# Loads of the three repeated fields moved from ACT to POOL, first chunks of W moved from SP to ACT

**Trace summary.** How to read it: one execution, slowest core, us unless ns; L and a number is a source line. 1 busy time by engine, 2 the same in 40 slices (tenths; PEclk the granted TensorE clock), 3 DMA queues, 4 the chain that set the end, 5 groups by cost and what they waited for, 6 DMA issues and landing times.

```text
span 806.9 us, 9348 instructions
## 1 busy us (share of the span) xinstructions
PE 768.1 (95%) x3312; PEld 623.2 (77%) x3312; DVE 693.0 (86%) x586; ACT 160.4 (20%) x405; POOL 271.4 (34%) x390
## 2 busy tenths in 40 slices
PE   6999999999999997999999888999999999999994
PEld 4888887888788885888776666888888888888883
DVE  3999999999989876898788767999999899899894
ACT  4322222121221220121122211222112112212200
POOL 6643334234432432232233322333133223223310
PEclk9999999999999998999999999999999999999998
DMA  8999999999999999999999999999999999999998
GB/s 343 428 429 427 428 429 426 427 426 424 422 426 425 425 425 429 423 427 428 428 411 414 418 414 397 405 408 426 425 386 428 427 422 428 429 430 426 405 417 318
DMA packets 46750, 336.43 MB, mean 417 GB/s; under 512 B 5616, under 2 KB 5616, under 8 KB 29808
## 3 DMA queue, kind: packets, MB, share of 16 engines
q1 hardware_dynamic: 33120, 299.65, 88.4%
q10 hardware_dynamic: 11088, 28.84, 9.2%
q0 software_dynamic: 2496, 7.34, 2.3%
HBM read 46.40 MB, written 289.41 MB: 416 GB/s over the span
## 4 chain that ended last, share of the span: by engine, by line
PE 76%; DMA 17%; DVE 4%; issue 1%; POOL 1%; ACT 0%; DVEq 0%
PE prod_ps L332 26%; PE prod_ps L333 25%; PE prod_ps L334 25%; DMA out_dram<-pages 17%; DVE pages L437 3%; DVE x_lo L404 1%; DMA pages<-x_dram 0%; POOL w_lo L273 0%; ACT x_hi L372 0%; POOL x_lo L281 0%; DVE pages L442 0%; DVEq L182 0%; ACT w_hi L359 0%; DVEq L441 0%
## 5 line engine op out<-in xcount | busy, mean ns | idle before, releaser
L437 DVE TENSOR_TENSOR pages<-prod_ps,pages 128x1024 f32<-128x1024 f32 x550 | 651.6, 1218 | 74.6 <-DMA out_dram<-pages 45.0
L332 PE MATMUL prod_ps<-x_hi,w_hi 128*128 128x512 f32 x1104 | 436.4, 395 | 28.1 <-DVE pages L437 12.6
L333 PE MATMUL prod_ps<-x_lo,w_hi 128*128 128x512 f32 x1104 | 433.1, 392 | 0.0
L334 PE MATMUL prod_ps<-x_hi,w_lo 128*128 128x512 f32 x1104 | 432.9, 392 | 0.0
L273 POOL TENSOR_TENSOR w_lo<-w_sb,w_hi 128x128 fp32r<-128x128 f32 x276 | 130.5, 474 | 483.1 <-ACT w_hi L359 483.0
L332 PEld LDWEIGHTS prod_ps<-x_hi,w_hi 128*128 128x128 f32 x1104 | 208.9, 189 | 86.8 <-issue 18.6
L334 PEld LDWEIGHTS prod_ps<-x_hi,w_lo 128*128 128x128 f32 x1104 | 209.2, 190 | 44.2
L333 PEld LDWEIGHTS prod_ps<-x_lo,w_hi 128*128 128x128 f32 x1104 | 209.2, 190 | 41.6
L359 ACT CAST w_hi<-w_sb 128x128 fp32r<-128x128 f32 x276 | 82.0, 299 | 594.4 <-PE prod_ps L334 591.3
L281 POOL TENSOR_TENSOR x_lo<-pages,x_hi 128x512 fp32r<-128x512 f32 x96 | 133.0, 1388 | 28.1 <-ACT x_hi L372 24.8
L372 ACT CAST x_hi<-pages 128x512 fp32r<-128x512 f32 x128 | 79.3, 622 | 27.3 <-PE prod_ps L334 15.1
## 6 DMA issues: line engine op xcount, KB each, us to landing
out_dram<-pages SPq DMA_DIRECT2D x113, 2048.0 KB, 16.8
out_dram<-pages SPq DMA_DIRECT2D x98, 512.0 KB, 11.3
w_sb<-w_dram ACTq DMA_DIRECT2D x66, 256.0 KB, 10.4
pages<-x_dram ACTq DMA_DIRECT2D x11, 1024.0 KB, 11.1
pages<-x_dram SPq DMA_DIRECT2D x8, 1024.0 KB, 15.4
pages<-x_dram POOLq DMA_DIRECT2D x6, 1008.0 KB, 19.3
pages<-x_dram SPq DMA_DIRECT2D x4, 256.0 KB, 4.1
out_dram<-pages SPq DMA_DIRECT2D x4, 256.0 KB, 7.4
```

The lines of the kernel that those rows point to most:

```text
L332: nc.tensor.matmul(prods[:, cols(b)], hi[:], x_hi[g % X_SLOTS][:], start=True, stop=False)
L333: nc.tensor.matmul(prods[:, cols(b)], hi[:], x_lo[g % X_SLOTS][:], start=False, stop=False)
L334: nc.tensor.matmul(prods[:, cols(b)], lo[:], x_hi[g % X_SLOTS][:], start=False, stop=True).then_inc(prod_ready, 1)
L437: nc.vector.tensor_tensor(page[k][:, half], prod_ps[q % 2][:, half], src[:, half], ALU.mult).then_inc(piece_done, 1)
```

**Old kernel.**

| | us |
| --- | --- |
| median of 3 runs | 810.15 |
| lowest and highest | 808.28, 810.4 |
| profiled execution, own time | 808.79 |
| span of the profiled execution | 806.9 |
| TensorE (PE) busy | 768.1 (95%) |
| VectorE (DVE) busy | 693.0 (86%) |
| POOL busy | 271.4 (34%) |
| ACT busy | 160.4 (20%) |

**Task.**

```python
F = x.shape[1]                       # x: (2048, 24, 128), W: (276, 128, 128)
pairs = np.array(list(itertools.combinations(range(F), 2)), dtype=np.int32)
pi, pj = (pairs[:, 0], pairs[:, 1])
xi = x[:, pi, :]
xj = x[:, pj, :]
p = jnp.einsum('bpe,pef->bpf', xi, W) * xj
```

**Patch.** The second load of fields 2, 1 and 0 is issued by POOL, as those of fields 15 to 9 already are: partitions 0 to 125 in one DMA and the last two in another, with the same limit on a row of the DMA (`POOL_ROW`). It takes its page 11 pairs ahead of the row's first pair instead of 7 (POOL issues it 3 pairs after that), and its landing has semaphores of its own. At the start ACT issues the first three chunks of W before its first rounding, and SP issues only fields.

```diff
--- before.py
+++ after.py
@@ -35,6 +35,8 @@
 POOL_FIELDS = (15, 14, 13, 12, 11, 10, 9)
 POOL_FIRST_PART, POOL_PART = 108, 126
 POOL_ROW = 4096
+
+X_AHEAD_AGAIN = 11
 
 POOL_BEHIND = 3
 
@@ -82,7 +84,7 @@
         loads[0] += [(fields - 2, 1), (fields - 3, 1), (fields - 1, 1)]
         known = set(loads[0])
         for r, (i, _, nth) in enumerate(rows):
-            ahead = X_AHEAD_EARLY if r < EARLY - 1 + TWICE else X_AHEAD_POOL if i in POOL_FIELDS else X_AHEAD
+            ahead = X_AHEAD_EARLY if r < EARLY - 1 + TWICE else X_AHEAD_AGAIN if nth == 2 else X_AHEAD_POOL if i in POOL_FIELDS else X_AHEAD
             if (i, nth) not in known:
                 loads[max(0, self.first[r] - ahead)].append((i, nth))
                 known.add((i, nth))
@@ -161,10 +163,10 @@
 
     def loaded(self, f, nth):
 
-        return 16 * (nth - (f == self.rows[0][0]) + (f in POOL_FIELDS))
+        return 16 * (1 - (f == self.rows[0][0]) + self.by_pool(f, nth))
 
     def by_pool(self, f, nth):
-        return f in POOL_FIELDS and nth == 1
+        return f in POOL_FIELDS or nth == 2
 
 
 def pair_products_kernel(nc, x, w, out):
@@ -197,6 +199,7 @@
 
         x_first = [sem(f"x_first{b}") for b in range(NB)]
         x_loaded = [sem(f"x_loaded{f}") for f in range(F)]
+        x_again = [sem(f"x_again{f}") for f in range(TWICE)]
         w_loaded = [sem(f"w_loaded{k}") for k in range(W_SLOTS)]
         w_hi_ready = sem("w_hi_ready")
         w_split = sem("w_split")
@@ -215,16 +218,16 @@
         def cols(b):
             return slice(b * BLOCK, (b + 1) * BLOCK)
 
+        def landed(f, nth):
+
+            return x_again[f] if nth == 2 else x_loaded[f]
+
         def sent(part, k):
 
             return couple_sent[k // 2] if part == COUPLE else (low_sent if part == LOW else high_sent)[k]
 
         @block.sync
         def _(sp):
-            def load_w(c):
-                sp.dma_start(w_sb[c % W_SLOTS][:], w[:, c * W_CHUNK:(c + 1) * W_CHUNK, :]).then_inc(
-                    w_loaded[c % W_SLOTS], 16)
-
             def load_x(f, nth):
                 sp.dma_start(page[plan.field_page[f, nth]], x[f]).then_inc(x_loaded[f], 16)
 
@@ -233,11 +236,7 @@
             k = plan.field_page[first, 1]
             for b in range(NB):
                 sp.dma_start(page[k][:, cols(b)], x[first, :, cols(b)]).then_inc(x_first[b], 16)
-                if b == 0:
-                    load_w(0)
-            for c, (f, nth) in enumerate(plan.loads[0][1:], 1):
-                if c < W_SLOTS:
-                    load_w(c)
+            for f, nth in plan.loads[0][1:]:
                 load_x(f, nth)
 
             for q in range(PAIRS):
@@ -290,7 +289,7 @@
                     pool.wait_ge(piece_done, HALVES * plan.load_freed[f, nth])
                 cut = POOL_FIRST_PART if f == POOL_FIELDS[0] else POOL_PART
                 for rows in (slice(0, cut), slice(cut, P)):
-                    pool.dma_start(page[k][rows], x[f, rows], max_dma_last_dim=POOL_ROW).then_inc(x_loaded[f], 16)
+                    pool.dma_start(page[k][rows], x[f, rows], max_dma_last_dim=POOL_ROW).then_inc(landed(f, nth), 16)
 
             split_x(0, 0)
             for q in range(SPLIT_SLOTS - 1):
@@ -337,7 +336,8 @@
         @block.scalar
         def _(act):
             def load_w(c):
-                act.wait_ge(w_split, W_CHUNK * (c - W_SLOTS + 1))
+                if c >= W_SLOTS:
+                    act.wait_ge(w_split, W_CHUNK * (c - W_SLOTS + 1))
                 act.dma_start(w_sb[c % W_SLOTS][:], w[:, c * W_CHUNK:(c + 1) * W_CHUNK, :]).then_inc(
                     w_loaded[c % W_SLOTS], 16)
 
@@ -364,13 +364,15 @@
                 if r == 0:
                     act.wait_ge(x_first[b], 16)
                 elif b == 0:
-                    act.wait_ge(x_loaded[f], plan.loaded(f, nth))
+                    act.wait_ge(landed(f, nth), plan.loaded(f, nth))
                 if g >= X_SLOTS:
 
                     rr, bb = divmod(g - X_SLOTS, NB)
                     act.wait_ge(prod_ready, NB * plan.last[rr] + bb + 1)
                 nc.scalar.copy(x_hi[g % X_SLOTS][:], page[plan.field_page[f, nth]][:, cols(b)]).then_inc(x_hi_ready, 1)
 
+            for c in range(W_SLOTS):
+                load_w(c)
             round_x(0, 0)
             for q in range(SPLIT_SLOTS - 1):
                 round_w(q)
```

**Estimate beforehand.** The prediction took TensorE alone to bound the kernel from about 503 to 794 us; 810.15 us plus 1.5 us for scarce pages, with zero for moved loads and start, gave 811.6 us, range 808.5 to 815.5.

**Outcome.** Run time went up by 0.62%.

The kernel after the change takes 815.28 us (median of 6 runs, 812.89 to 815.65) against 809.96 us before (6 runs, 808.28 to 810.77): ratio 1.0062, 95% interval 1.005 to 1.0074. It is slower by some 5 us. The span of the profiled execution went from 806.9 to 813.7 us.

What follows compares the result with a forecast made beforehand.

Steps and rivals of the forecast that it cites:

- the time a load has: Repeated loads issued by POOL: 8 pairs of 2.79 us, 22 us, against 19.3 us to landing, so they land in time.
- two pages for four pairs: Products around pair 176: first repeated load takes its page four pairs earlier, leaving two pages; up to 5 us, taken as 1.5.
- smoother DMA there: Dips in DMA rate near the repeated loads leave TensorE at 10.00 of 10 us, so smoothing them gains nothing.
- The start: W issued in parallel brings later fields about 1 us sooner but shares engines with x's first block: zero, 0.5 us either way.
- every microsecond lost there reaches the end: In the two-page stretch, any TensorE loss lengthens the whole kernel, as TensorE never rests again.

**Why the prediction's direction came true and its main reason did not.**

The prediction gave 811.6 us, 808.5 to 815.5, with no measurable change as the likeliest and slower more likely than faster. It was 815.28 us against 809.96 us before, at the edge of the range, and clearly slower. The sum leaned the right way by luck: the 1.5 us that it added are for a shortage of pages that did not come, and the cost that did come stood in it at nothing. Two of its steps were wrong and one cost was missing.

**Main cause: a load that lands too late.** The second load of field 0, issued by POOL 11 pairs ahead, was on its way until about 673.9 us, while ACT was ready to round it (to make the high part that TensorE multiplies) at 668.45 us. ACT waited 5.4 us, POOL and VectorE behind it, and TensorE was idle for 2.9 us. After that idle time its granted clock was 0.59 in one stretch of 5 us and 0.73 in the next, where matmuls follow each other every 0.43 us (the 1.2 GHz level) instead of 0.23 (2.4 GHz). Idle and slow clock together cost 6.3 us at this one row. With only this load taken three pairs earlier the kernel took 809.75 us; with only this load given back to ACT, 7 pairs ahead as before the change, it took 810.69 us; the kernel before took 810.51 us beside them. Either way the whole loss goes, so lateness is the cause, and not that POOL issues the load.

**The step that failed: the time a load has.** The prediction said that a load 11 pairs ahead, less the 3 that POOL is behind, has 8 pairs or 22 us, against 19.3 us to landing. But the data is wanted by ACT's rounding of block 0, which the code places at `early`, the last pair but one of the row before. That leaves 6 pairs of 2.72 us, 16.3 us, and the trace has 15.6 (issue at 652.87 us, ACT ready at 668.45). The landing time was taken from the large part, in loads at 130 to 320 us; the small one stood beside it at 21.1 us, and a load is there when its last part is. Here the last part was there 21.0 us after the first was issued, and 15.6 us against 21.0 gives the wait that was measured.

**The step that failed: two pages for four pairs.** The prediction held that the longer lead would leave the products of pairs 176 to 179 only two pages, for 1.5 to 5 us. That needs fields 16 to 23, which hold eight of the pages, to stay until pair 179. They leave one by one: field 3's row (pairs 172 to 179) uses each of them for the last time, so that the first page is free after pair 172, and from pair 176 on no product takes the page of one less than four pairs before it. VectorE's waits for stores from 508 to 530 us were 0.8 us before and 0.9 after. The stretch never came. The prediction also placed the loads of the kernel before near 527, 589 and 653 us; its trace has them issued at 535.0, 592.1 and 652.0.

**The cost that was missing: where POOL issues.** With the change POOL issues field 2's load in the last pair of a row, ahead of its own two subtractions for the next row. The timeline of POOL, kernel after:

```profile
533.90 1.36 POOL L292 DMA_DIRECT2D pages<-x_dram  x2 [0.23 <-issue]
535.28 2.52 POOL L280 TENSOR_TENSOR x_lo<-pages,x_hi 128x512 fp32r<-128x512 f32 x2
```

VectorE does one such subtraction (`x_lo`) for the same row. There it stretches over POOL's two, from 534.85 to 538.37 us, 3.52 us instead of 1.21, and TensorE loses 1.87 us to the next row. The kernel before had the same thing at another field's load, and it could have been read there: POOL issues at 133.18 us for 1.50 us, and

```profile
134.36 3.43 DVE L404 TENSOR_TENSOR x_lo<-pages,x_hi 128x512 fp32r<-128x512 f32 x1 [0.79 <-ACT x_hi L372]
```

With field 2's load issued one pair later (and field 0's three pairs earlier) `x_lo` fell back to 1.21 us and the row to its 19.06 us, so the loss at this row is shown. The kernel's time doesn't show it: with field 0's load given back to ACT this row still lost its 1.9 us, at 810.69 against 810.51 us, and with the row's loss gone too the kernel took 812.18 us, as other loads came late. The Trainium skill, "SBUF — State Buffer", section "SBUF: two separate sides", says that VectorE with two SBUF inputs and a reading GpSimd operation exclude each other at a shared port, the one behind waiting for the other's whole instruction. The trace agrees at the end: the stretched `x_lo` ends 0.57 us behind the end of POOL's pair (537.80 us). At the front it is open: `x_lo` starts 0.43 us ahead of POOL's pair, while POOL still issues the load, and yet comes behind both. No run here took POOL's reads away, so the port itself is not proved.

**Why POOL's load is slow there.** In the same stretch ACT's load of one piece with rows of 8 KB landed in 12.3 us and POOL's with rows of 4 KB in 15.4 and 20.2 us. With rows of 8 KB for POOL's too its parts took 12.3 and 14.4 us, there was no wait, and the kernel took 811.61 us. So the size of the packets is a part of why the load is late, while SP's 2 MB stores are under way. How large a part is open, as with 4 KB rows the last part landed after 17.2 to 21.3 us in four traces and 8 KB rows have one trace. The Trainium skill, "DMA: Bandwidth & Descriptors", section "Queues, rings and completion order", says that each DMA engine goes round its queues packet by packet, where a packet is a bundle of descriptors. By estimate from that rule, a queue whose descriptors are smaller gets less beside one with large ones, and the run agrees in direction.

**What held.** The repeated loads stand in a stretch that TensorE bounds, and smoother DMA there gave nothing. The start was taken as zero, give or take half a microsecond: TensorE's first matmul came 1.1 us later (7.90 against 6.78 us), but VectorE's `x_lo` at the row boundary near 88 us stood at 88.10 and 88.08 us, and with the start alone the kernel took 809.23 against 810.51 us, a little better than that. That every microsecond lost there reaches the end was too strong: of 8.9 us that TensorE lagged in the trace, the tail gave 2.1 back, and with field 0's load given back to ACT, where TensorE still lost the 1.9 us at the row of pair 180, the kernel was as fast as before.

**What to carry to other kernels.**

Count a load's time from its issue to the first engine that reads it, by the place in that engine's program, not to the row that it is for, and set against it the landing of the last part, in the stretch where it will run. When a load is moved to another queue, its lead has to be found anew: 12 us to landing by one engine's queue, in rows of 8 KB, was 20 by another's, in rows of 4 KB. Look as well at what the issuing engine does next: 1.4 us of issuing ahead of work that others wait for cost TensorE 1.9 us at that row.

**What the runs showed of the hardware.**

- Time to landing of the same 1 MB by POOL in two parts, in the same kernel: 7.6 us at 534 us, 13.7 us at 594 us, 20.2 us at 653 us. SP's stores took 68%, 67% and 82% of the DMA engines' time in those stretches (533 to 550, 593 to 610 and 653 to 674 us). One median over the kernel tells little.
- Half as many packets for the same bytes on POOL's queue: 20.2 to 14.4 us to the last landing, one trace each.
- After 2.5 us of idle time (and 0.5 us more, 1.6 us later) TensorE's matmuls stood 0.43 us apart instead of 0.23 for some 7 us, until about 682.8 us: 3.4 us lost, more than the 2.9 us of idle time ahead of it.
